# Graph edge stage on one Trainium2 core: cell rows copied to all partitions by TensorE from f16 pieces, attribute maximum found in the prologue, one accumulation group in the PSUM bank shared with the sums

### Which function is being tuned?

```python
# layer 0
a_in = segment_sum(feat_in[src] * iw[:, None], dst, N)
a_out = segment_sum(feat_out[dst] * ow[:, None], src, N)
# layer 1, three times
e_msg = edge_attr @ We[l].T + be[l]
agg = segment_sum(x[src] + e_msg, dst, n) * inv_deg
# layers 2 and 3
out = segment_sum(h[src] * norm[:, None], dst, n)
```

### What does the change do?

What it does, in five parts:

1. `cell_rows`, its store and its 49 broadcast loads go. VectorE splits the turned cell numbers in the prologue into two f16 pieces (a multiple of 4096 and the rest, less a constant that is taken up in `cell_neg`). TensorE copies row r of these to all partitions: two matmuls of 128 columns into one third of PSUM bank 6 (`row(r)`), a ring of three rows. `distance` reads the ring in PSUM, waits for the row, and `row(r)` waits for the distance two before.
2. The 13 loads for the largest attribute are issued by GpSimd, the first two at once and the others after the features are normalised and stored (`h_d`, now also GpSimd's); VectorE reads them ahead of the reductions over the features. The loads of the first 7 chunks of attributes (`EARLY`) are GpSimd's too, before its first scatter. The two matmuls for the scale come before the loop.
3. The lag of 48 slots goes: `attributes(t)` and `one_hot(t)` belong to slot t, the loop is 392 slots long instead of 439.
4. Bank 6 is taken by the rows, so the last 125 destinations are summed in bank 7 beside the sums and claims. That group is opened by the first matmul in the bank; all matmuls there add (`start=False`), and ScalarE writes zeros over the sums once per chunk after reading them. The matmul of these 125 columns comes one slot later, ahead of `sums`.
5. `VALS` is 14 instead of 6.

```diff
-    LAG_C = 6
-    LAG = EC * LAG_C
-    VALS = 6
+    VALS = 14
+    EARLY = 7
...
 # GpSimd, ahead of the scatters
+            for i in range(2):
+                load_peaks(i)
+            pool.wait_ge(S["stat"], 3)
+            for lo, hi in ((0, K0), (K0, P)):
+                pool.dma_start(by_node(h_d)[lo:hi], Xn[lo:hi]).then_inc(S["h_kept"], 16)
+            for i in range(2, PEAK_LOADS):
+                pool.wait_ge(S["peak_read"], i - 1)
+                load_peaks(i)
...
+            for c in range(EARLY):
+                if c >= 2:
+                    pool.wait_ge(S["attr_lo"], c - 1)
+                pool.dma_start(attr32[c % 2], attr_main[:, EC * c:EC * c + EC, :]).then_inc(early_in[c % 2], 16)
...
 # ScalarE
             def distance(t):
-                c, k = divmod(t, EC)
-                if k == 0:
-                    act.wait_ge(rows_in[c % 2], 16 * (c // 2 + 1))
+                act.wait_ge(S["rows_ready"], min(max(t + 2, 3), ET))
                 if t >= 2:
                     act.wait_ge(S["eq_done"], t - 1)
-                act.activation(apart[t % 2].rearrange("p (j n) -> p j n", j=3), rows[c % 2][:, k:k + 3], ACT.Abs,
-                               bias=cell_neg[:, t:t + 1]).then_inc(S["abs_done"], 1)
-                if k == 1 and 0 <= c + 1 < CH and c:
-                    load_rows(c + 1)
+                act.activation(apart[t % 2], rows, ACT.Abs, bias=cell_neg[:, t:t + 1]).then_inc(S["abs_done"], 1)
...
 # sums_out, ScalarE
                 act.activation(ded_s[c % 2], ded(c)[:, 0:88], ACT.Copy).then_inc(S["ded_read"], 1)
+                if c + 2 >= CH:
+                    return
+                act.wait_ge(S["ded_read"], c + 1)
+                act.activation(ded(c)[:, 0:88], ded_s[c % 2], ACT.Copy, scale=0.0).then_inc(S["ded_zeroed"], 1)
...
 # TensorE
+            def row(r):
+                b, q = divmod(r, 128)
+                n = min(128, ET - 128 * b)
+                if r >= 3:
+                    pe.wait_ge(S["abs_done"], r - 1)
+                for c, one in enumerate((pick_hi, ident16)):
+                    last = pe.matmul(rows[:, (r % 3) * 128:(r % 3 + 1) * 128], one[0:n, q:q + 1].to_broadcast([n, 128]), pieces[0:n, c, b],
+                                     start=c == 0, stop=c == 1, skip_group_check=True)
+                last.then_inc(S["rows_ready"], 1)
+
+            for r in range(AHEAD + 2):
+                row(r)
+            for t in range(ET + 1):
+                if t:
+                    u = t - 1
+                    pe.wait_ge(S["w_ready"], t)
+                    if u % EC == 0 and u:
+                        pe.wait_ge(S["ded_read"], u // EC)
+                        pe.wait_ge(S["ded_zeroed"], min(u // EC, CH - 2))
+                    attributes_end(u)
+                    sums(u)
+                if t + AHEAD + 2 < ET:
+                    row(t + AHEAD + 2)
                 if t < ET:
                     claim(t)
-                if t == LAG:
-                    pe.wait_ge(S["tr_read"], TR_AT["peak_a2"])
-                if t >= LAG:
-                    attributes(t - LAG)
+                    attributes(t)
...
 # VectorE, after the features are normalised and before the reductions over them
+            for i in range(PEAK_LOADS + 1):
+                dve.wait_ge(peak_in[i % 2], 16 * (i // 2 + 1))
+                n, v = (128, peak_buf[i % 2]) if i < PEAK_LOADS else (TAIL, peak_buf[i % 2][0:TAIL, 0:EA])
+                dve.tensor_reduce(peaks_a[0:n, 0, i:i + 1], v, AX.X, ALU.max)
+                last = dve.tensor_reduce(peaks_a[0:n, 1, i:i + 1], v, AX.X, ALU.min)
+                last.then_inc(S["peak_read"], 1)
```

More of the change, by code:

```diff
@@ L280, in build_gnn @@
         attr_in = [sem(f"attr_in{s}") for s in range(2)]
+        early_in = [sem(f"early_in{s}") for s in range(2)]
         landed = [sem(f"landed{s}") for s in range(2)]
@@ L357, in _ @@
                              zero_block.unsqueeze(1).to_broadcast([128, REPEAT, ZERO])).then_inc(S["zeroed"], 16)
[L359 to L373, removed]
+            for c in range(EARLY, CH):
+                sp.wait_ge(S["attr_lo"], c - 1)
                 n = min(EC, EM - EC * c)
@@ L632, in _ @@
                 step_equal(t)
-            for t in range(ET + LAG):
+            for t in range(EC * CH + 1):
                 c, k = divmod(t, EC)
@@ L871, in claim @@
                     pe.wait_ge(S["be_ready"], 1)
-                    pe.matmul(d_claim(0), same[0][:, 0, 1], weights[:, 0, 1:2], start=True, stop=True, skip_group_check=True).then_inc(S["claim_done"], 1)
+                    pe.matmul(d_claim(0), pairs(0, 0), weights[:, 0, 1:2], start=True, stop=True, skip_group_check=True).then_inc(S["claim_done"], 1)
                     return
@@ L889, in sums @@
                     pe.wait_ge(S["eq_done"], v + 1)
-                    pe.matmul(d_sum(t), same[v // EC % 3][:, v % EC, 0], weights[:, v, 0:9], start=False, stop=True, skip_group_check=True)
-                pe.matmul(d_before(t), before[c % 2][:, k], w_now[t % 4][:, 0:1], start=True, stop=True, skip_group_check=True).then_inc(S["sum_done"], 1)
+                    pe.matmul(d_sum(t), pairs(v, t), weights[:, v, 0:9], start=False, stop=True, skip_group_check=True)
+                pe.matmul(d_before(t), before[c % 2][:, k], w_now[t % 4][:, 0:1], start=False, stop=True, skip_group_check=True).then_inc(S["sum_done"], 1)
             def attributes(t):
@@ L1233, in _ @@
                     link(last)
+            dve.wait_ge(S["cell_ready"], 2)
+            dve.wait_ge(S["masks"], 5)
+            blocks = (slice(0, 128), slice(0, 384)), (slice(0, ET - 384), slice(384, 512))
+            turned_cells, flat_pieces = psum[:, 0, :], pieces.rearrange("p c b n -> p c (b n)")
+            for s in blocks:
+                last = dve.tensor_scalar(upper_half[s], turned_cells[s], 1.0 / 4096, ROUND, ALU.mult, ALU.add)
+            link(last)
+            for s in blocks:
+                last = dve.tensor_scalar(upper_half[s], upper_half[s], ROUND, None, ALU.subtract)
+            link(last)
+            for s in blocks:
+                dve.tensor_scalar(flat_pieces[s[0], 0, s[1]], upper_half[s], float(HALF), None, ALU.subtract)
+                dve.scalar_tensor_tensor(out=flat_pieces[s[0], 1, s[1]], in0=upper_half[s], scalar=-4096.0, in1=turned_cells[s], op0=ALU.mult, op1=ALU.add)
+            dve.tensor_scalar(pick_hi, ident16[:, :], 4096.0, None, ALU.mult).then_inc(S["pieces_ready"], 1)
             dve.wait_ge(S["bias_in"], 16 * 21)
@@ L1342, in one_hot @@
                 dve.tensor_scalar(onehot[t % 3], iota16, dst_c[:, t:t + 1], None, ALU.is_equal).then_inc(S["onehot_ready"], 1)
+            attr_low(0)
             earlier(0)
-            for t in range(ET + LAG + EC):
+            for t in range(EC * CH + EC):
                 c, k = divmod(t, EC)
-                if LAG <= t < LAG + ET:
-                    one_hot(t - LAG)
+                if t < ET:
+                    one_hot(t)
                 if k == 7 and c + 1 < CH:
                     earlier(c + 1)
-                if k == 4 and 0 <= c + 1 - LAG_C < CH:
-                    attr_low(c + 1 - LAG_C)
+                if k == 4 and c + 1 < CH:
+                    attr_low(c + 1)
```

145 lines of the change are left out of this document (71 added, 74 removed).

### Where does the old version spend its time?

How to read it: one execution, slowest core, us unless ns; L and a number is a source line. 1 busy time by engine, 2 the same in 40 slices (tenths; PEclk the granted TensorE clock), 3 DMA queues, 4 the chain that set the end, 5 groups by cost and what they waited for, 6 DMA issues and landing times.

```text
span 3223.1 us, 36451 instructions
## 1 busy us (share of the span) xinstructions
PE 2547.6 (79%) x14593; PEld 1397.2 (43%) x14593; DVE 1684.7 (52%) x1858; ACT 1255.8 (39%) x2535; POOL 822.0 (26%) x611
## 2 busy tenths in 40 slices
PE   0561047777777777889999799998999989999896
PEld 0320023333333333445444444555555665545543
DVE  3442579999999996555555545102122234132314
ACT  0138057677777613666666513001011121111203
POOL 3000467777777752223222200000000000000000
PEclk9795579999999999999999999999999999999897
DMA  9999853333333324777777543323323224333242
GB/s 371 405 386 409 269 110 49 59 58 59 59 59 53 44 17 153 236 245 245 247 237 242 144 124 75 124 72 106 105 81 96 96 78 127 109 111 105 84 148 67
DMA packets 220444, 472.29 MB, mean 147 GB/s; under 512 B 85174, under 2 KB 132942, under 8 KB 220044
## 3 DMA queue, kind: packets, MB, share of 16 engines
q1 hardware_dynamic: 140885, 426.39, 39.1%
q0 software_dynamic: 57360, 0.92, 4.9%
q10 hardware_dynamic: 22023, 42.59, 4.1%
HBM read 319.59 MB, written 150.22 MB: 146 GB/s over the span
## 4 chain that ended last, share of the span: by engine, by line
PE 48%; DMA 13%; POOL 11%; SPq 10%; DVE 8%; issue 6%; ACT 4%; ACTq 0%; DVEq 0%; POOLq 0%
PE psum L1050 25%; POOL cell_mat L515 11%; PE psum L998 11%; DMA cell_mat<-ROW 10%; SPq L356 10%; PE psum L930 6%; ACT Q L664 3%; DVE AR L1342 2%; DVE Q L1407 2%; PE psum L944 2%; DMA Q<-cell_mat 1%; PE psum L1067 1%; ACT Q L655 1%; DMA cell_mat<-SA 1%; PE psum L1077 1%
## 5 line engine op out<-in xcount | busy, mean ns | idle before, releaser
L1050 PE MATMUL psum<-FR 125*128 125x500 f16 (+1 forms) x4200 | 822.3, 355 | 20.8 <-DVE FR L1461 20.8
L515 POOL DMA_INDIRECT cell_mat<-ROW x391 | 622.9, 1593 | 534.7 <-DMA cell_mat<-SA 327.5
L900 PE MATMUL psum<-AR,Q 128*128 128x500 f16 (+1 forms) x2737 | 592.8, 356 | 183.7 <-DVE AR L1342 179.8
L1342 DVE TENSOR_SCALAR AR<-Q,ROW 128x3125 f16<-128x3125 f16 x391 | 721.2, 1900 | 7.0 <-PE psum L900 0.5
L1050 PEld LDWEIGHTS psum<-FR 125*128 125x128 f16 x4200 | 387.7, 98 | 428.9 <-issue 44.3
L900 PEld LDWEIGHTS psum<-AR,Q 128*128 128x128 f16 x2737 | 237.4, 98 | 455.2 <-DVE AR L1342 182.3
L1488 DVE SCALAR_TENSOR_TENSOR Q<-psum,small,ROW 128x1000 f32<-128x1000 f32 (+1 forms) x42 | 48.2, 1147 | 712.6 <-PE psum L1050 712.5
L1407 DVE SCALAR_TENSOR_TENSOR Q<-Q,small 125x1000 f16<-125x1000 f32 (+1 forms) x175 | 251.1, 1438 | 178.7 <-ACT Q L664 178.5
L524 POOL CAST Q<-Q 128x500 f16<-128x500 f32 (+1 forms) x175 | 173.8, 994 | 487.7 <-DMA Q<-cell_mat 472.2
L998 PE MATMUL psum<-wl,Q 128*125 128x256 f32 (+1 forms) x1100 | 286.8, 401 | 5.7 <-ACT Q L721 3.0
L944 PE MATMUL psum<-Q,FR 125*128 125x500 f16 (+1 forms) x1050 | 233.9, 360 | 60.2 <-DVE Q L1407 58.4
(11 more groups left out here) (278 smaller groups left out, 2324.1 us busy)
## 6 DMA issues: line engine op xcount, KB each, us to landing
cell_mat<-SA SPq DMA_DIRECT2D x39, 3000.0 KB, 31.7
Q<-cell_mat SPq DMA_DIRECT2D x150, 750.0 KB, 5.3
FR<-count_mat SPq DMA_DIRECT2D x180, 625.0 KB, 3.8
AR<-cell_rows ACTq DMA_DIRECT2D x47, 640.0 KB, 4.2
count_mat<-Q SPq DMA_DIRECT2D x150, 125.0 KB, 4.9
AR<-in_edge_attr SPq DMA_DIRECT2D x13, 960.0 KB, 4.9
Q<-in_edge_attr SPq DMA_DIRECT2D x48, 256.0 KB, 4.3
cell_mat<-ROW POOLq DMA_INDIRECT x391, 3.1
```

The source lines that it names most:

```text
L515: pool.indirect_dma_start(out=cell_mat, out_offset=bass.IndirectOffsetOnAxis(ap=at[c % VALS][:, k:k + 1], axis=0), in_=vals[c % VALS][:, k ...
L900: last = pe.matmul(a, own_attr, onehot[t % 3][:, t0:t0 + nt], start=t == 0, stop=t == ET - 1, skip_group_check=True)
L1050: last = pe.matmul(a[:, hh, 0:w], parts[:, c, t, f], slot(m, j)[0:P, i_, :], start=t == 0 and c == 0, stop=t == NT - 1 and c == 1, skip_gr ...
L1342: dve.tensor_scalar(onehot[t % 3], iota16, dst_c[:, t:t + 1], None, ALU.is_equal).then_inc(S["onehot_ready"], 1)
```

### How fast was the old version?

| | us |
|---|---|
| median of 3 runs (3226.44 to 3229.79) | 3229.17 |
| the profiled execution's own time | 3224.97 |
| its span | 3223.1 |
| VectorE busy | 1684.7 (52%) |
| TensorE matmuls busy | 2547.6 (79%) |
| GpSimd busy | 822.0 (26%) |

### What did the forecast say?

Full DMA engines until 353 us, then VectorE's one-hots were taken to bound. One-hots end 114 us earlier, the scatters' tail eats about 30, so the sweep starts 88 us earlier: 3137 profiled, 3141 median; range 3115 to 3197.

### What happened to the run time?

Change in run time: -2.6%.

| | us |
|---|---|
| before, 4 runs on the same chip (3226.44 to 3230.55) | 3229.48 |
| changed, 4 runs (3143.62 to 3146.35) | 3144.98 |
| ratio changed / before, 95% interval | 0.974 (0.9723 to 0.9757) |
| the profiled execution's own time, its span | 3144.16, 3142.4 |

The change is faster by 84.5 us; the forecast was 88.

A forecast was written before the change was run, and what follows sets the result against it.

The forecast's parts named there:

- Prologue: Before the edge loop, VectorE's steps from normalising at 144 to the fourth one-hot at about 322 us instead of 441.8.
- GpSimd's queue beside a busy VectorE: DMAs moved to GpSimd: a skill rule has them wait under VectorE operations; the trace showed no block, so none was counted.
- The longer prologue: Rival: GpSimd's later issues wait for reductions, or the store drains at half rate; 25 to 45 us, 3166 to 3186; 15%.
- Pace of the one-hots: Edge loop: VectorE keeps 16.6 us per chunk, TensorE reaches 1.70 us of a 2.08 us slot; last one-hot ends at 1126.
- The chain through three engines: Edge loop: claim to distance makes some 1.4 us in ScalarE beside 1.5 us of attribute matmuls; cost nothing.
- the slower rival: Edge loop: TensorE and ScalarE fall into turns, a slot takes 2.7 us instead of 2.06; 3390 us; 8%.
- Start of the scatters: Once the zeros land: net 12.2 MB more at 393 GB/s is 31 us, so 353.5 becomes 385.
- Pace of the scatters: GpSimd in the edge loop: 1.93 us per scatter instead of 2.10 once the broadcasts of `cell_rows` are gone.
- The rival with 2.10 us: Scatters keep their old pace, GpSimd ends at 1209 and the sweep starts at 1214: 3194 us; 12%.
- Tail: Loop's end: 15 scatters left after the last full chunk's values, done at 1155; eats about 30 of the 114 us.
- Landing waits: Sign to look for: scatters' waits for landings below 20 us in all, with waits for VectorE near the end instead.
- The rival with a shorter prologue: Loads not held behind the store, 45 us less; one-hots end at 1081, GpSimd bounds at 1143: 3129 us; 10%.

The follow-up runs named there:

- the two broadcast experiments: Kernel before with only the maximum moved and the lag removed, broadcasts kept: 3197.99 us; changed kernel with an unread 576 KB broadcast per chunk added: 3198.87 us.

### Why was the prediction right?

The time was forecast at 3141 and measured at 3145; the mechanism, the places and the shares held. Step by step:

- **Prologue.** Predicted 144, 152.5, 196, 256, 284, 305, 322; measured 143.8 (first reduction), 152.1, 183.4, 258.5, 286.7, 307.1, 323.9. Two terms were off and nearly cancelled, which is luck. The `h_d` store landed in 26.4 us (33.6 its slower part), not in 40 to 45, so the third load came 13 us early; the loads then took 9.4 us to land, not 7, and a pair took 13.7 to 15.2 us, not 11: about +15. Both came from the same mistake: I fixed the queues' shares from one queue and one moment, the store from ScalarE's, the loads from half the rows alternating.
- **GpSimd's queue beside a busy VectorE.** A load of 960 KB was issued in 0.53 to 0.59 us next to the reductions, the last early load in 0.54 next to one-hots. The scatters took 1577 ns on the mean between 442 and 1095 us, and the last ten, when no one-hot ran any more, 1553:

```profile
L535 POOL DMA_INDIRECT cell_mat<-ROW x10 | 15.5, 1553 | 3.1 <-issue 3.1
```

  That bounds a block by the one-hots at about 0.02 us each. The Trainium skill, "SBUF — State Buffer", section "Who interferes with whom", says that a reduction on trn2 never contends with GpSimd for the port pair they share, and that VectorE operations in a two-port mode do. For the reductions the trace agrees with it; for the one-hots no row shows a block, nor in which mode they run. The prediction held the rule up against the reductions as well; by this section it does not reach them. The longer prologue had 15%.
- **Pace of the one-hots.** 323.92 to 1131.1 are 807 us, predicted 799 + 5. VectorE 98.70 before and after; TensorE 82.4, predicted 1.70 of 2.08 = 82; the two row matmuls, taken at 0.11 us, added 0.09 when issued twice.
- **The chain through three engines.** Its term was mis-sized on the safe side: from claim to the end of the distance it takes 1.2 us, not 1.4, as ScalarE's operations overlap. With 0.5 us to spare in an ordinary slot, the slower rival (8%) was farther off than my text made it: 0.46 us more in every slot still cost only the priming.
- **Start of the scatters.** Predicted 385, measured 389.5, set by the zeros as forecast (9.27 us of wait), with the seventh load at 379.7 (predicted 374).
- **Pace of the scatters.** Predicted 1.93, measured 1.96. The reading of 44 scatters against 312 in the earlier trace rows was right, and the two broadcast experiments show it. The rival with 2.10 us is what these kernels measured: 3198 and 3199, priced at 3194.
- **Tail.** Last scatter predicted near 1152 and 3 to land; measured 1155.5, cells asked for at 1159.1 (predicted 1155), sweep at 1164.4 (1160). Landing waits were to be below 20 us in all and were 29.1 in the middle stretch alone. That sign was wrong by its own row: 4.5 us for 44 scatters are 0.10 each, 40 us for 391. Measured were 29.1/334 = 0.09, and the pace, which was summed from the row itself, held.
- **The rest** was counted the same and is 3.5 us longer. The median stands 0.8 above the profiled execution here, not 4 as before, which by luck gives that back.

The rival with a shorter prologue was priced at 3129 with the loads not held behind the store. That edit was made and gave 3132.6, by the cause that the text names: GpSimd bounds (last scatter at 1138.1 and sweep at 1146.9 in its fastest run; predicted 1148). The prologue itself became not 45 us shorter but 14 to 18 (first one-hots at 299.9 against 313.9 and 317.5), since ScalarE's projections came next.

**Open.** By what means a broadcast delays the landing of an indirect write (queue, memory or the partitions' side) was not tried; only that it does is shown. Where the 29 us of landing waits that remain come from, the attribute loads or the scatters themselves, was not tried either; in the trace from 500 to 900 us 7.9 of their 19.7 us stand at scatters 2 to 4 us behind an attribute load, and the rest is spread over the time between two loads, which speaks for the loads as a part of it only. Not run: a loop with fewer or larger scatters, part 1 alone (the last scatter was 58 us ahead of the last one-hot before, so little would be expected of it), and parts 2 and 3 one without the other. The 3.5 us behind the loop are read beside the clock, not traced to it.

### What carries over to other kernels?

A transfer that nobody waits for in the loop can still cost: look at how long other queues' transfers take to land while it runs, and compare a stretch with it and one without it in the trace before. When one engine's chain is shortened by 118 us, work out at once when the next one ends; here GpSimd's scatters gave back a quarter of it, and with two engines that end within 25 us of each other an edit to one is worth only what the other lets through. Order a queue by who waits: 3 MB that nobody reads for 1.6 ms (stored at 144 us, first read at 1768) stood ahead of loads on the critical path and cost 10 to 12 us.

### What did the runs show of the hardware?

- A 640 KB or 576 KB broadcast per 16.6 us, off the critical path, took 256 KB loads from 2.7 to 4.2 and 4.5 us and cost the indirect writes 0.14 to 0.15 us each, at a DMA share of only 0.36 to 0.37 (0.28 without). Most of it is one wait of 1 to 2 us at the scatter some 5 us behind each broadcast.
- ScalarE starts its next operation ahead of the end of the last: 0.46 us from distance to distance that take 0.56 each. Reading 384 float32 columns from PSUM takes 563 ns where from SBUF it took 601. The Trainium skill, "ScalarE: Activation LUTs", section "What ACT_TABLE_LOAD costs", gives an overlap of about 93 ns back to back, and 280 ns + 0.833 ns per column for an operation with a bias per partition, which is 600 ns for 384 columns. The overlap agrees with the trace, the 600 with the SBUF row alone; the PSUM row is 37 ns below it, and there the measurement decides.
- Queues beside full zero traffic: a 960 KB load takes 9.4 us to land, where with the zeros landed it mostly took 4.9; 3 MB in 1 KB rows on GpSimd's queue land in 26.4 us, faster than I had worked out from ScalarE's queue. The 125 KB stores of `hT_d`, beside the zeros in both kernels, went from 8.0 to 13.2 us when the attribute loads and the store of `h_d` joined.
- The scatters kept GpSimd 1.55 us each with no one-hot running and 1.56 to 1.61 us on the mean beside them, with or without broadcasts; most of the spread between kernels is in the waits.
